# A mixture-of-experts layer: low parts taken two products later, down projections four units behind the gate, scaling in place, six buffers for product and cast

## The chip, the cores and the metric

The kernel runs on one core of a Trainium2 chip. The metric is the device time of one execution in microseconds (us); smaller is better. Three runs of the kernel before gave 784.27, 785.05 and 785.97 us.

## The reference

Eight batches of 512 tokens with 128 channels go through an attention block and then a mixture of experts, with a residual and a layer norm after each. Cut to what matters:

```python
# attention: k and v normalised per head; a d x d matrix per head in place of a softmax
kv  = einsum('bhqd,bhqe->bhde', k, v) / Q * temperature + attn_bias
att = einsum('bhqd,bhde->bhqe', q, kv) + x
x   = layernorm(x + gelu(att @ p1_w.T + p1_b) @ p2_w.T + p2_b + x)
# experts: 64 experts with 64 hidden units each, and one shared expert with 128
scores = sigmoid(x @ gate_w.T) + gate_bias        # best 4 of 8 groups, then the best 6 experts
comb   = normalised weights of the six, zero for the others
h      = silu(einsum('th,eih->eti', x, eg_w)) * einsum('th,eih->eti', x, eu_w)
routed = einsum('eti,ehi,te->th', h, ed_w, comb)
shared = (silu(x @ sg_w.T) * (x @ su_w.T)) @ sd_w.T
out    = layernorm(x + shared + routed)
```

All experts are computed for all tokens, and `comb` is zero for those that were not picked.

## The kernel before, in words

Everything lies with channels or hidden units on the 128 partitions and the 512 tokens of a batch along the free dimension. The hidden units of the experts are cut into 33 units of 128: unit 0 is the shared expert, units 1 to 32 hold two routed experts each. For precision a float32 matrix product is made of three matmuls: each operand is split into a high part (a cast to the matmul's own 32-bit format) and a low part (the value less its high part), and high x high, high x low and low x high are added up (`three`, L322).

A batch is 33 **steps**, one for each unit. What one unit goes through:

1. TensorE (PE): gate and up projections, three matmuls each, into one of two pairs of PSUM banks (`gate_up`, L340). The gate of step s waits for the Silu of the unit that last used the bank, the up projection for its product.
2. ScalarE (ACT): Silu of the gate (L582).
3. VectorE (DVE): product with the up projection, read from PSUM (L886).
4. GpSimd (POOL): product times the routing weights `comb` (L799); unit 0 needs none.
5. ACT: cast to the high part, `hid_hi` (L591), in the step after.
6. DVE: the low part, `hid_lo` = value less `hid_hi` (L900), both from SBUF.
7. PE: down projection, three matmuls that add into `y_ps` (`down`, L361).

Each engine works through its own list, written out step by step, and the engines meet by semaphores alone. Within a step a list has three places, AHEAD, AMID and BEHIND, and tables (`PE_AT`, `ACT_AT`, `DVE_AT`, `POOL_AT`) say at which of them a piece of other work stands. The other work is the attention, the first layer norm and the routing of the *next* batch, and the second layer norm of the batch *before*: batch b's experts and batch b+1's attention run side by side. The last batch has no next one.

The order of an engine's list in step s is: PE `gate_up(s)`, then a down projection; ACT Silu(s), then cast(s-1); DVE product(s), then low part(s-1). Every buffer of the chain (Silu, product, scaled value, high part, low part) is a ring of three. PE's down projection of unit s-3 stands in step s (`LAG` = 3); step 32 holds two, of units 29 and 30, and the last two stand in steps 0 and 1 of the next batch. Step 2 starts the next sum in `y_ps` with the residual (L358).

Between two batches stands one chain: DVE makes the routing weights of the next batch (`weigh`, L1111, at the end of step 32), PE transposes them (`turn_weights`, L466, in step 1 AMID), ACT copies them to `comb` (L596), and only then may POOL scale unit 1. Other pieces that are spoken of below: `q_proj` (step 3) and `kv_proj` (steps 1 and 2, L379) on PE; `sum_squares`, a chain of small Newton steps for inverse roots, and `normalise_kv` on DVE in steps 3 to 10; `rest_kn` (L979, step 11) on DVE, for which PE's `k_t_v` (L398, step 13) waits; `scale_ktv` and `add_ktv` (L985 to L1011, step 13) on DVE, which lead to `attend` on PE in step 16.

Batch 0, batch 7 and a loop over the two batches between (run three times) are each written out, so the program is long; each engine has its own loop.

Of the kernel before, what the change touches and what calls it, by code (L numbers as in the profile page):

```python
# [6 lines left out]
def post_ln_block(  # L7
# [31 lines left out]
    P = 128  # L39
# [16 lines left out]
    LAG = 3  # L56
    R = 3
    SPARE = (0, 18)


    ctx = ExitStack()
    with ctx:
# [12 lines left out]

        work = sb("work", [P, 3 * R, T])
        silu = [work[:, i, :] for i in range(R)]
        prod = [work[:, 2 * R + i, :] for i in range(R)]
        hid = [work[:, R + i, :] for i in range(R)]
# [59 lines left out]
        by_k, by_v = sb("by_k", [P, 2, P]), sb("by_v", [P, 2, P])  # L139
# [26 lines left out]
        hid_lo = [sb(f"hid_lo{i}", [P, T], f32r) for i in range(R)]  # L166
# [80 lines left out]
        def kn_part(t, part):  # L247
# [17 lines left out]
            split_x=(0, AHEAD), take_weights=(1, AMID), take_y=(1, BEHIND),  # L265
# [8 lines left out]
            rest_x=(1, AHEAD), add_bias_0=(1, AMID), add_bias_1=(3, AHEAD),  # L274
# [46 lines left out]
        def _(pe):  # L321
# [39 lines left out]
            def down(b, step):  # L361
                pe.wait_ge(s_hhi, chunks_done(b, step))
                pe.wait_ge(s_hlo, chunks_done(b, step))
                last = three(y_ps[:, :], *weights(2, step), hid_hi[step % R][:, :],
                             hid_lo[step % R][:, :], start=False, stop=(step == NS - 1))
# [203 lines left out]
            for step in range(NS - 2, NS):  # L569
                down(NB - 1, step)  # L570
# [4 lines left out]
        def _(act):  # L575

            def gate_act(b, side, first, step):
# [3 lines left out]
                wait(act, s_prod, chunks_done(b, step - R))  # L581
                act.activation(silu[step % R], banks(side, step)[0][:, :], ACT.Silu)\  # L582
                    .then_inc(s_silu, 1)

            def hidden_hi(b, step):
# [5 lines left out]
                act.copy(hid_hi[step % R][:, :], hid[step % R]).then_inc(s_hhi, 1)  # L591
# [135 lines left out]
            def batch(b, side, first, last):  # L727
                for step in range(NS):
# [3 lines left out]
                    if step >= 1:  # L732
                        hidden_hi(b, step - 1)
                    elif not first:
                        hidden_hi(b - 1, NS - 1)
# [617 lines left out]
```

## Time and profile before

| what | value |
|---|---|
| median of three runs | 785.05 us |
| the profiled execution, whole | 778.24 us |
| its span, first to last instruction | 776.5 us |
| mean granted TensorE clock | 0.979 |
| busy PE, DVE, ACT, POOL | 691.7, 647.6, 426.9, 424.8 us |

The first 65 us of the span load and split the weights and make batch 0's attention. Then a batch takes 88 to 91 us, the last one 71. In the views PE's matmul spans overlap: a 512-column matmul is drawn 0.39 to 0.40 us long, but the next one starts 0.23 us later. So after a wait the engine has in truth idled some 0.17 us longer than the bracket says. DVE's spans overlap a little too: the next instruction starts up to 0.09 us before the one ahead has ended.

### The profile page before, as it was taken

How to read it: one execution, taken by the hardware profiler on the slowest of the kernel's cores; microseconds unless marked ns; L12 is line 12 of the kernel's file. 1: busy time of each engine (PE TensorE's matmuls, PEld its weight loads, DVE VectorE, ACT ScalarE, POOL GpSimd, SP SyncE). 2: the span in 40 equal slices, each digit the busy share in tenths (PEclk: the TensorE clock that was granted, in tenths of full speed). 3: DMA queues.
4: the chain of work that ended last, by engine and by line, in shares of the span. 5: the costliest groups of instructions: out<-in, count | busy, mean ns of one | idle time of the engine just before them, and what ended most of it. 6: DMA issues, size and time to landing. Idle time of an engine off the chain costs nothing.

```text
span 776.5 us, 11479 instructions
## 1 busy us (share of the span) xinstructions
PE 691.7 (89%) x3049; PEld 538.9 (69%) x3049; DVE 647.6 (83%) x1253; ACT 426.9 (55%) x867; POOL 424.8 (55%) x287
## 2 busy tenths in 40 slices
PE   7669989897998889988998989978899979989994
PEld 6557667685776667766776767756677757768873
DVE  6888987979888997879888897879978898787675
ACT  4334457554774447554664548545475546655653
POOL 4535556546555465545555556534655455656662
PEclk8988999999999999999999999999999999999998
DMA  6320000000000000000000000100000000000000
GB/s 221 104 73 1 0 15 0 1 1 1 1 12 18 0 1 1 27 2 0 1 0 28 0 0 1 27 3 0 0 0 27 1 0 1 0 15 0 1 9 20
DMA packets 7159, 11.90 MB, mean 15 GB/s; under 512 B 576, under 2 KB 4672, under 8 KB 7104
## 3 DMA queue, kind: packets, MB, share of 16 engines
q1 hardware_dynamic: 6816, 11.04, 4.4%
q10 hardware_dynamic: 288, 0.30, 0.2%
q14 instruction: 42, 0.34, 0.2%
q8 instruction: 13, 0.21, 0.1%
HBM read 9.25 MB, written 2.10 MB: 15 GB/s over the span
## 4 chain that ended last, share of the span: by engine, by line
issue 57%; POOL 22%; DVE 8%; PE 8%; ACT 2%; POOLq 1%; DMA 1%; DVEq 0%; SPq 0%; ACTq 0%
POOL work L799 21%; POOL kn L803 1%; DVE tmp L945 1%; ACT hid_hi L591 1%; DVE work L886 1%; DMA xt<-x_t_in 1%; PE y_ps L324 1%; POOLq L795 1%; PE gate_ps L326 1%; PE gate_ps L325 1%; PE gate_ps L324 1%; PE up_ps L324 1%; DVE var L937 1%; PE up_ps L326 1%; PE up_ps L325 1%
## 5 line engine op out<-in xcount | busy, mean ns | idle before, releaser
L799 POOL TENSOR_TENSOR work<-work,comb 128x512 f32<-128x512 f32 x255 | 379.8, 1500 | 303.4 <-DVE work L886 277.3
L900 DVE TENSOR_TENSOR hid_lo<-work,hid_hi 128x512 fp32r<-128x512 f32 x264 | 258.0, 977 | 65.0 <-ACT hid_hi L591 63.8
L591 ACT CAST hid_hi<-work 128x512 fp32r<-128x512 f32 x264 | 164.0, 621 | 223.5 <-POOL work L799 216.5
L886 DVE TENSOR_TENSOR work<-work,up_ps 128x512 f32<-128x512 f32 x248 | 168.7, 680 | 20.7 <-PE up_ps L326 7.5
L582 ACT ACTIVATE work<-gate_ps 128x512 f32<-128x512 f32 x248 | 148.0, 597 | 40.5 <-PE gate_ps L326 39.9
L324 PE MATMUL y_ps<-hid_hi,moe_hi 128*128 128x512 f32 x264 | 110.6, 419 | 48.2 <-ACT hid_hi L591 33.4
L324 PEld LDWEIGHTS y_ps<-hid_hi,moe_hi 128*128 128x128 f32 x264 | 49.6, 188 | 83.8 <-ACT hid_hi L591 63.0
L326 PE MATMUL y_ps<-hid_hi,moe_lo 128*128 128x512 f32 x264 | 104.7, 397 | 0.0
L325 PE MATMUL y_ps<-hid_lo,moe_hi 128*128 128x512 f32 x264 | 103.6, 392 | 0.0
L324 PE MATMUL up_ps<-xn_hi,moe_hi 128*128 128x512 f32 x248 | 99.3, 401 | 1.2 <-DVE work L886 1.0
L324 PE MATMUL gate_ps<-xn_hi,moe_hi 128*128 128x512 f32 x248 | 98.6, 398 | 0.0
L326 PE MATMUL gate_ps<-xn_hi,moe_lo 128*128 128x512 f32 x248 | 98.1, 396 | 0.0
L326 PE MATMUL up_ps<-xn_hi,moe_lo 128*128 128x512 f32 x248 | 97.7, 394 | 0.0
L325 PE MATMUL gate_ps<-xn_lo,moe_hi 128*128 128x512 f32 x248 | 97.5, 393 | 0.0
L325 PE MATMUL up_ps<-xn_lo,moe_hi 128*128 128x512 f32 x248 | 97.4, 393 | 0.0
L324 PEld LDWEIGHTS up_ps<-xn_hi,moe_hi 128*128 128x128 f32 x248 | 46.6, 188 | 20.0 <-DVE work L886 11.2
L326 PEld LDWEIGHTS y_ps<-hid_hi,moe_lo 128*128 128x128 f32 x264 | 49.7, 188 | 11.5
L325 PEld LDWEIGHTS gate_ps<-xn_lo,moe_hi 128*128 128x128 f32 x248 | 46.9, 189 | 10.4
L325 PEld LDWEIGHTS y_ps<-hid_lo,moe_hi 128*128 128x128 f32 x264 | 49.9, 189 | 5.9
L326 PEld LDWEIGHTS gate_ps<-xn_hi,moe_lo 128*128 128x128 f32 x248 | 46.8, 189 | 10.3
L324 PEld LDWEIGHTS gate_ps<-xn_hi,moe_hi 128*128 128x128 f32 x248 | 46.9, 189 | 9.8
L326 PEld LDWEIGHTS up_ps<-xn_hi,moe_lo 128*128 128x128 f32 x248 | 46.7, 188 | 10.0
(179 smaller groups left out, 894.4 us busy)
## 6 DMA issues: line engine op xcount, KB each, us to landing
work<-moe_w_in SPq DMA_DIRECT2D x9, 704.0 KB, 4.1
xt<-x_t_in SPq DMA_DIRECT2D x8, 256.0 KB, 2.7
out<-z_out SPq DMA_DIRECT2D x8, 256.0 KB, 2.3
shared<-proj_in SPq DMA_DIRECT2D x1, 352.0 KB, 3.0
row<-rows_in ACTq DMA_DIRECT2D x1, 288.0 KB, 5.7
col<-cols_in ACTq DMA_DIRECT2D x1, 7.0 KB, 3.2
```

The source lines that it names most:

```text
L324: pe.matmul(out, w_hi, m_hi, start=start, stop=False)
L325: pe.matmul(out, w_hi, m_lo, start=False, stop=False)
L326: return pe.matmul(out, w_lo, m_hi, start=False, stop=stop)
L582: act.activation(silu[step % R], banks(side, step)[0][:, :], ACT.Silu)\
L591: act.copy(hid_hi[step % R][:, :], hid[step % R]).then_inc(s_hhi, 1)
L795: pool.wait_ge(s_prod, chunks_done(b, step))
L799: pool.tensor_tensor(hid[step % R], prod[step % R], comb[:, :], ALU.mult).then_inc(s_scaled, 1)
L803: pool.tensor_tensor(out, whole, hi, ALU.subtract).then_inc(done, 1)
L886: dve.tensor_tensor((hid if step == 0 else prod)[step % R], silu[step % R], banks(side, step)[1][:, :], ALU.mult).then_inc(s_prod, 1)
L900: dve.tensor_tensor(hid_lo[step % R][:, :], hid[step % R], hid_hi[step % R][:, :], ALU.subtract).then_inc(s_hlo, 1)
L937: last = dve.tensor_scalar(var[:, cols_of], ssq[:, cols_of], 1.0 / size, EPS, ALU.mult, ALU.add)
L945: last = dve.scalar_tensor_tensor(r, y, -0.5, y, ALU.mult, ALU.mult)
```

## The change

The low part of unit s-2, not s-1, stands behind product(s) (`LO_LAG` = 2). The down projection of unit s-4 stands in step s (`LAG` = 4); there is one in every step, also in step 32, and the last four stand in steps 0 to 3 of the next batch. The residual moves from step 2 to step 4, and ACT's copy of `y_ps` (`take_y`) from step 1 to step 3. GpSimd multiplies in place, in a ring of six that the product writes directly (`hid`); the high part has six buffers too, Silu and low part keep three. `hidden_lo` now waits for the down projection that last read its buffer, the product for the low part six units back; GpSimd's wait for the low part and the product's wait for the scaling are gone. `by_k` and `by_v` share room with another buffer, and `add_bias_0` goes one place back in step 1. No matmul, no cast and no elementwise operation is added or removed.

```diff
-    LAG = 3
-    R = 3
+    LAG = 4
+    S = 3
+    R = 6
+    LO_LAG = 2
...
-        prod = [work[:, 2 * R + i, :] for i in range(R)]
-        hid = [work[:, R + i, :] for i in range(R)]
+        work = sb("work", [P, S + R, T])
+        hid = [work[:, S + i, :] for i in range(R)]
...
+        def slot(side, step):
+            return (side * NS + step) % R
...
-            split_x=(0, AHEAD), take_weights=(1, AMID), take_y=(1, BEHIND),
+            split_x=(0, AHEAD), take_weights=(1, AMID), take_y=(3, BEHIND),
...
+                    if step == LAG:
+                        residual(b, side)
                     if step >= LAG:
-                        down(b, step - LAG)
-                    elif step < 2 and not first:
-                        down(b - 1, step + NS - 2)
-                    if step == NS - 1:
-                        down(b, NS - LAG)
-                    if step == 2:
-                        residual(b, side)
+                        down(b, side, step - LAG)
+                    elif not first:
+                        down(b - 1, 1 - side, NS + step - LAG)
...
-                wait(pool, s_hlo, chunks_done(b, step - R))
-                pool.tensor_tensor(hid[step % R], prod[step % R], comb[:, :],
-                                   ALU.mult).then_inc(s_scaled, 1)
+                k = slot(side, step)
+                pool.tensor_tensor(hid[k], hid[k], comb[:, :], ALU.mult).then_inc(s_scaled, 1)
...
-                    wait(dve, s_scaled, scaled_done(b, step - R) if step > R
-                         else scaled_done(b - 1, NS - R + step % R))
-                dve.tensor_tensor((hid if step == 0 else prod)[step % R], silu[step % R],
+                wait(dve, s_hlo, chunks_done(b, step - R))
+                dve.tensor_tensor(hid[slot(side, step)], silu[step % S],
                                   banks(side, step)[1][:, :], ALU.mult).then_inc(s_prod, 1)
...
-            def hidden_lo(b, step):
+            def hidden_lo(b, side, step):
                 dve.wait_ge(s_hhi, chunks_done(b, step))
-                dve.tensor_tensor(hid_lo[step % R][:, :], hid[step % R],
-                                  hid_hi[step % R][:, :], ALU.subtract).then_inc(s_hlo, 1)
+                k = slot(side, step)
+                wait(dve, s_down, chunks_done(b, step - S))
+                dve.tensor_tensor(hid_lo[step % S][:, :], hid[k], hid_hi[k][:, :], ALU.subtract)\
+                    .then_inc(s_hlo, 1)
...
-                    if step >= 1:
-                        hidden_lo(b, step - 1)
+                    if step >= LO_LAG:
+                        hidden_lo(b, side, step - LO_LAG)
                     elif not first:
-                        hidden_lo(b - 1, NS - 1)
+                        hidden_lo(b - 1, 1 - side, NS + step - LO_LAG)
```

On TensorE, around the end of a batch in the loop: the last up projection of step 32, then steps 0 and 1 of the next batch. `y_ps<-hid_hi` is the first matmul of a down projection (its number is the ring's buffer), `a_ps0` and `a_ps1` are step 0's gate and up. Before:

```order
L324 MATMUL up_ps1<-xn_hi1,moe_hi1 128x512
...
L324 MATMUL y_ps<-hid_hi2,moe_hi2 128x512
...
L324 MATMUL y_ps<-hid_hi0,moe_hi2 128x512
...
L324 MATMUL a_ps0<-xn_hi0,moe_hi0 128x512
...
L324 MATMUL y_ps<-hid_hi1,moe_hi2 128x512
...
L466 MATMUL a_ps2<-ident,comb_tok 128x128 x4
...
L324 MATMUL y_ps<-hid_hi2,moe_hi2 128x512
```

Now:

```order
L330 MATMUL up_ps1<-xn_hi1,moe_hi1 128x512
...
L330 MATMUL y_ps<-hid_hi1,moe_hi2 128x512
...
L330 MATMUL a_ps0<-xn_hi0,moe_hi0 128x512
...
L330 MATMUL y_ps<-hid_hi2,moe_hi2 128x512
...
L472 MATMUL a_ps2<-ident,comb_tok 128x128 x4
...
L330 MATMUL y_ps<-hid_hi3,moe_hi2 128x512
```

One down projection is gone from step 32, and those of steps 0 and 1 belong to units 29 and 30 where they belonged to units 31 and 32.

On VectorE, steps 4 and 5 of the second batch in the loop. `up_ps` marks a product, `hid_lo` a low part, `ssq` a sum of squares, `var` the first small step of the inverse roots. Before:

```order
L886 TENSOR_TENSOR work<-work,up_ps1 128x512 [waits scaled_done]
L900 TENSOR_TENSOR hid_lo0<-work,hid_hi0 128x512 [waits hid_hi_done]
L924 TENSOR_REDUCE ssq<-shared 128x64 [waits s_ksq]
...
L886 TENSOR_TENSOR work<-work,up_ps0 128x512 [waits scaled_done]
L937 TENSOR_SCALAR var<-ssq 128x128 [waits s_ksum]
L900 TENSOR_TENSOR hid_lo1<-work,hid_hi1 128x512 [waits hid_hi_done]
```

Now:

```order
L885 TENSOR_TENSOR work<-work,up_ps1 128x512 [waits hid_lo_done,up_ready,silu_done]
L900 TENSOR_TENSOR hid_lo2<-work,hid_hi2 128x512 [waits down_done,hid_hi_done]
L924 TENSOR_REDUCE ssq<-shared 128x64 [waits s_ksq]
...
L885 TENSOR_TENSOR work<-work,up_ps0 128x512 [waits hid_lo_done,up_ready,silu_done]
L937 TENSOR_SCALAR var<-ssq 128x128 [waits s_ksum]
L900 TENSOR_TENSOR hid_lo0<-work,hid_hi3 128x512 [waits down_done,hid_hi_done]
```

The instructions stand in the same places; only the unit of the low part is one older (unit 2 in step 4, where it was unit 3), and the waits differ.

## Rows read from the trace of the kernel before

**Rows 1.** The page, part 1: busy time, share of the span, instructions.

```profile
PE 691.7 (89%) x3049; PEld 538.9 (69%) x3049; DVE 647.6 (83%) x1253; ACT 426.9 (55%) x867; POOL 424.8 (55%) x287
```

**Rows 2.** The page, part 5: busy us, mean ns | idle before, its releaser.

```profile
L799 POOL TENSOR_TENSOR work<-work,comb 128x512 f32<-128x512 f32 x255 | 379.8, 1500 | 303.4 <-DVE work L886 277.3
L900 DVE TENSOR_TENSOR hid_lo<-work,hid_hi 128x512 fp32r<-128x512 f32 x264 | 258.0, 977 | 65.0 <-ACT hid_hi L591 63.8
L591 ACT CAST hid_hi<-work 128x512 fp32r<-128x512 f32 x264 | 164.0, 621 | 223.5 <-POOL work L799 216.5
L886 DVE TENSOR_TENSOR work<-work,up_ps 128x512 f32<-128x512 f32 x248 | 168.7, 680 | 20.7 <-PE up_ps L326 7.5
L582 ACT ACTIVATE work<-gate_ps 128x512 f32<-128x512 f32 x248 | 148.0, 597 | 40.5 <-PE gate_ps L326 39.9
```

**Rows 3.** By stretch, batch 4: DVE steps 5-12, 13-26, 27-32. PE, PEld, DVE, ACT, POOL.

```profile
438.53:460.81 22.28, 18.03 (x80) 13.32 (x79) 22.01 (x32) 9.46 (x17) 12.80 (x9) 1.00 0.00 0
460.81:496.07 35.26, 34.57 (x153) 26.68 (x152) 28.41 (x53) 24.37 (x56) 20.07 (x15) 1.00 0.00 0
496.07:514.32 18.25, 15.88 (x73) 12.32 (x72) 15.68 (x53) 8.05 (x17) 10.69 (x7) 1.00 0.13 31
```

**Rows 4.** PE in time, batch 3's end into batch 4: start us, us, instruction.

```profile
416.42 0.39 PE L324 MATMUL y_ps<-hid_hi,moe_hi 128*128 128x512 f32 x1
...
417.11 0.39 PE L324 MATMUL gate_ps<-xn_hi,moe_hi 128*128 128x512 f32 x1
...
418.16 0.50 PE L324 MATMUL up_ps<-xn_hi,moe_hi 128*128 128x512 f32 x1 [0.20 <-DVE work L886]
...
421.38 0.47 PE L324 MATMUL y_ps<-hid_hi,moe_hi 128*128 128x512 f32 x1 [1.55 <-DVE hid_lo L900]
...
424.33 0.47 PE L324 MATMUL y_ps<-hid_hi,moe_hi 128*128 128x512 f32 x1 [0.64 <-DVE hid_lo L900]
...
426.48 0.60 PE L466 MATMUL a_ps<-ident,comb_tok 128*128 128x128 f32 x4
...
428.32 0.39 PE L324 MATMUL gate_ps<-xn_hi,moe_hi 128*128 128x512 f32 x1
...
435.73 0.39 PE L324 MATMUL gate_ps<-xn_hi,moe_hi 128*128 128x512 f32 x1
```

**Rows 5.** DVE in time, from batch 3's end to batch 4, step 6.

```profile
424.55 0.69 DVE L1111 TENSOR_TENSOR comb_tok<-picked,top_inv 128x512 f32<-128x512 f32 x1
...
435.40 0.69 DVE L886 TENSOR_TENSOR work<-work,up_ps 128x512 f32<-128x512 f32 x1 [0.90 <-PE up_ps L326]
436.27 1.74 DVE L900 TENSOR_TENSOR hid_lo<-work,hid_hi 128x512 fp32r<-128x512 f32 x1 [0.18 <-ACT hid_hi L591]
...
438.53 0.67 DVE L886 TENSOR_TENSOR work<-work,up_ps 128x512 f32<-128x512 f32 x1
...
439.26 0.68 DVE L900 TENSOR_TENSOR hid_lo<-work,hid_hi 128x512 fp32r<-128x512 f32 x1
...
442.60 1.79 DVE L900 TENSOR_TENSOR hid_lo<-work,hid_hi 128x512 fp32r<-128x512 f32 x1
```

**Rows 6.** POOL in time, steps 5 and 6 of batch 4.

```profile
439.28 1.82 POOL L799 TENSOR_TENSOR work<-work,comb 128x512 f32<-128x512 f32 x1 [1.82 <-DVE work L886]
442.56 1.28 POOL L799 TENSOR_TENSOR work<-work,comb 128x512 f32<-128x512 f32 x1 [1.46 <-DVE work L886]
```

**Rows 7.** DVE in time, step 13 of batch 4.

```profile
462.73 1.12 DVE L900 TENSOR_TENSOR hid_lo<-work,hid_hi 128x512 fp32r<-128x512 f32 x1 [1.24 <-ACT hid_hi L591]
463.77 0.15 DVE L985 COPY k_tot<-a_ps 128x1 f32<-128x1 f32 x1
```

**Rows 8.** PE in time, steps 13 and 16 of batch 4.

```profile
459.18 1.20 PE L398 MATMUL a_ps<-kn 128*128 128x258 f32 x8 [0.98 <-DVE kn L979]
...
468.56 0.47 PE L324 MATMUL y_ps<-hid_hi,moe_hi 128*128 128x512 f32 x1 [0.34 <-DVE hid_lo L900]
```

**Rows 9.** DVE in time, first product of the loop's next round (batch 5).

```profile
516.29 0.69 DVE L886 TENSOR_TENSOR work<-work,a_ps 128x512 f32<-128x512 f32 x1 [2.49 <-ACT work L582]
```

More of the change, by code:

```diff
@@ L74, in post_ln_block @@
         moe_lo = [sb(f"moe_lo{m}", [P, NS * P], f32r) for m in range(3)]
[L76 to L79 removed]
+        work = sb("work", [P, S + R, T])
+        silu = [work[:, i, :] for i in range(S)]
+        hid = [work[:, S + i, :] for i in range(R)]
         stage = [work[:, 3 * i:3 * i + 3, :].rearrange("p a t -> p (a t)")[:, 0:PC * P]
@@ L138, in post_ln_block @@
         w1, w2, w3, kvm = [sb(f"w{i}", [P, P]) for i in range(4)]
-        by_k, by_v = sb("by_k", [P, 2, P]), sb("by_v", [P, 2, P])
+        by_k, by_v = [shared[:, 2 * i * P:2 * (i + 1) * P].rearrange("p (a c) -> p a c", a=2)
+                      for i in range(2)]
         m_t, m_b, tq = w1, w2, w3
@@ L165, in post_ln_block @@
         hid_hi = [sb(f"hid_hi{i}", [P, T], f32r) for i in range(R)]
-        hid_lo = [sb(f"hid_lo{i}", [P, T], f32r) for i in range(R)]
+        hid_lo = [sb(f"hid_lo{i}", [P, T], f32r) for i in range(S)]
         z = sb("z", [P, T])
@@ L359, in residual, with down @@
                 pe.matmul(y_ps[:, :], centre[:, :], xn_lo[side][:, :], start=False, stop=False)
-            def down(b, step):
+            def down(b, side, step):
                 pe.wait_ge(s_hhi, chunks_done(b, step))
                 pe.wait_ge(s_hlo, chunks_done(b, step))
-                last = three(y_ps[:, :], *weights(2, step), hid_hi[step % R][:, :],
-                             hid_lo[step % R][:, :], start=False, stop=(step == NS - 1))
+                last = three(y_ps[:, :], *weights(2, step), hid_hi[slot(side, step)][:, :],
+                             hid_lo[step % S][:, :], start=False, stop=(step == NS - 1))
                 last.then_inc(s_down, 1)
@@ L568, in _ @@
             batch(NB - 1, 1, False, True)
-            for step in range(NS - 2, NS):
-                down(NB - 1, step)
+            for step in range(NS - LAG, NS):
+                down(NB - 1, 1, step)
             turn_y(NB - 1)
@@ L580, in gate_act, with hidden_hi @@
                     act.wait_ge(s_wlo, len(PIECES) - 2)
-                wait(act, s_prod, chunks_done(b, step - R))
-                act.activation(silu[step % R], banks(side, step)[0][:, :], ACT.Silu)\
+                wait(act, s_prod, chunks_done(b, step - S))
+                act.activation(silu[step % S], banks(side, step)[0][:, :], ACT.Silu)\
                     .then_inc(s_silu, 1)
-            def hidden_hi(b, step):
+            def hidden_hi(b, side, step):
                 if step == 0:
@@ L590, in hidden_hi @@
                 wait(act, s_down, chunks_done(b, step - R))
-                act.copy(hid_hi[step % R][:, :], hid[step % R]).then_inc(s_hhi, 1)
+                k = slot(side, step)
+                act.copy(hid_hi[k][:, :], hid[k]).then_inc(s_hhi, 1)
             def take_weights(n):
@@ L792, in _, with scale @@
         def _(pool):
-            def scale(b, step):
+            def scale(b, side, step):
                 pool.wait_ge(s_prod, chunks_done(b, step))
@@ L814, in batch @@
                     if step >= 1 and not (last and step == NS - 1):
-                        scale(b, step)
+                        scale(b, side, step)
                     here = (step, BEHIND)
@@ L875, in product, with scale_last @@
                 dve.wait_ge(s_up, chunks_done(b, step))
[L876 to L886 removed]
+                if first and step == 0:
+                    dve.wait_ge(s_wlo, len(PIECES) - 1)
+                if first and step == S:
+                    dve.wait_ge(s_wlo, len(PIECES))
+                wait(dve, s_hlo, chunks_done(b, step - R))
+                dve.tensor_tensor(hid[slot(side, step)], silu[step % S],
                                   banks(side, step)[1][:, :], ALU.mult).then_inc(s_prod, 1)
[L889 removed]
+            def scale_last(b, side, step):
                 dve.wait_ge(s_prod, chunks_done(b, step))
@@ L1287, in _ @@
             batch(NB - 1, 1, False, True)
-            hidden_lo(NB - 1, NS - 1)
+            for step in range(NS - LO_LAG, NS):
+                hidden_lo(NB - 1, 1, step)
             dve.wait_ge(s["zsq"], NB)
```

24 lines of the change are left out of this document (8 added, 16 removed).

## The prediction

> **What bounds the kernel now.** I read the busy shares first: PE 89%, DVE 83%, ACT and POOL 55% [rows 1]. The reader is to see two engines near their limit. PE is one of them in a stricter sense: the three matmuls of a down projection start at 416.42 and the next gate at 417.11, 0.69 us for three or 0.23 each [rows 4]. No matmul is added or removed, so time can be won only where PE idles, and the question is where that is and who ends it.
>
> The costliest groups come next [rows 2]. POOL idles 277 us for products, ACT 216 us for POOL, and DVE 63.8 us for the cast that its low part needs. That last wait is what the change takes away: the low part asked for is one unit older.
>
> Then the stretches of one batch [rows 3]. In DVE's steps 5 to 12, 22.28 us long, DVE is busy 22.01 and PE 18.03: DVE sets the pace. In steps 13 to 26 PE is busy 34.57 of 35.26: PE sets it. In steps 27 to 32 PE is short again by 2.4 us. So DVE's waits for casts are of use only where they delay something that PE waits for in the first or third stretch.
>
> The timelines of these places come last. At the end of a batch PE waits twice for a low part (1.55 us at 421.38, 0.64 at 424.33) and then goes on to turn the routing weights at 426.48 [rows 4]; DVE made those weights ready at 424.55 + 0.69 = 425.24 [rows 5].
>
> One pattern rules DVE's own times. A low part is 0.68 us long where it starts just ahead of POOL's scaling (439.26, scaling from 439.28), and that scaling then takes 1.82. Where the scaling starts first (442.56, 1.28 us), the low part behind it (442.60) takes 1.79 [rows 5, 6]. The two never run together: whoever comes second waits for the other's whole instruction. A product, with one input in PSUM, keeps 0.68 on the mean [rows 2]. So a wait of DVE for a cast may, once removed, come back as a wait for POOL.
>
> **The change, part by part.** Times are those of the profiled execution, and batch 4 stands for all.
>
> *End of a batch.* Today step 32 has two down projections; the second, at 421.38, waits for the low part behind product 31. In the changed order that place on DVE holds low part 29, which PE wants only after step 0's gate and up. Step 32's up projection starts at 418.16; with 0.69 for three matmuls, 0.1 for the restart (an estimate) and 0.69 for the one down projection the step ends at 419.64. Step 0's six matmuls last until 421.02; PE waits 0.36 until 421.38, does one down projection (422.07) and gate and up of step 1 (423.45). Then it stands before the routing weights, ready at 425.24, and I add 0.1 for the handover (an estimate): 425.35, 1.9 us idle. So the stalls of 1.55 + 0.17 and 0.64 + 0.17 us (the bracket and what the drawn spans hide) make room for 0.36 + 1.9: idle time of PE goes from 2.53 to 2.26, almost nothing. What has moved is the turn itself, from 426.48 to 425.35.
>
> From there the jobs up to step 2's gate are the same three (turn, a down projection, `kv_proj`): 428.32 - 426.48 = 1.84 us, so the gate starts at 427.19. From step 2's gate to step 5's took 435.73 - 428.32 = 7.41 us. The changed order has one down projection more there (units 31, 32 and 0, where it was 0 and 1): + 0.69. Step 5's gate starts at 435.29, 0.44 earlier than today.
>
> *Step 4.* Product 4 started 435.40. Step 4's gate is step 5's less three groups of three, 435.73 - 2.07 = 433.66; so a product that is not late starts 1.74 after its gate [rows 4, 5]. Product 5 at 438.53 was 435.73 + 1.74 = 437.47 plus 1.06 late, because low part 3 waited for its cast and then for POOL (1.74 us). Low part 2 is long cast, and starts right behind the product, ahead of POOL: 0.68. ACT's copy of `y_ps`, now in step 3 behind the last down projection, holds the next Silu up by some 0.4 (one ACT job of 0.6 [rows 2] less 0.2 of slack, an estimate). Product 4 then starts at 435.29 - 2.53 (step 4 with the residual's two matmuls) + 1.74 + 0.4 = 434.90; product, low part and sum of squares take 3 x 0.68 = 2.04, to 436.94; product 5 at 435.29 + 1.74 = 437.03 is not late. That is 1.50 us earlier than 438.53.
>
> *Steps 5 to 12.* DVE is full. None of its waits there is for a cast; the low parts wait for POOL. With the same places in the list the stretch keeps its 22.3 us and shifts as a whole. PE's down projection in step s needed low part s-3, behind product s-2; now it needs s-4, at the same place on DVE. So the longer lag gives PE no more room here. Bounds: half a scaling per step either way, 8 x 0.64 = 5 us per batch if the phase between DVE and POOL slips; I take 0.
>
> *Steps 13 to 16.* PE's `k_t_v` waits for DVE's `rest_kn` (0.98 us before 459.18 [rows 8]), which shifts with the stretch. In step 13 DVE waited 1.24 us for a cast and 1.12 for the low part before `scale_ktv` could start at 463.77 [rows 7]. The wait goes, POOL's turn takes part of it back: I take half, 0.6. The down projection in step 16 idled 0.34 + 0.17 us for the low part at the end of that chain [rows 8]; 0.5 goes.
>
> *Steps 17 to 32.* PE has no hole that the change could close until step 32, so 0.
>
> *POOL in place, the rings, fewer waits.* The scaling still reads two inputs and writes one; I cost it at 1.28 when free. Nothing that these edits release was waited for last. Cost 0. The new wait of low part s for down projection s-3 (PE's step s+1) stands behind product s+2, whose up projection is in PE's step s+2, so it is always over; were it not, DVE's whole list would stand behind it. Cost 0.
>
> *The end.* After the last product DVE has one low part more ahead of the last one: + 0.7.
>
> *Sum.* Batches 1 to 6 start after an end of batch and have the full stretch: 6 x 1.50 = 9.0. Step 16 in seven batches: 3.5. Into batch 7, only idle time recovered at the end of batch 6: 0.3. The end: - 0.7. Together 12.1 us. At the start of a loop round DVE stands still for 2.49 us [rows 9]; I take the same 1.50 there. The profiled execution, 778.2 with its span of 776.5, would become 766.1. The runs' median is 6.8 above it; 785.05 - 12.1 = **773.0 us**.
>
> The Trainium skill, "SBUF — State Buffer", section "Who interferes with whom", says that a VectorE instruction with two SBUF inputs contends with a GpSimd instruction that reads SBUF, that the one issued first holds the shared ports for its whole instruction, and that issue order decides who blocks. The trace agrees: 1.79 against 0.68, 1.82 against 1.28 [rows 5, 6]. The rule speaks against this change: a low part that waits for nothing is issued ahead of the scaling each time. By it the time is that of the rival "slower" below if the scaling is what the rest hangs on, and the sum above if it isn't.
>
> **The rivals.** *More.* The 1.9 us before the turn go as well. For it: DVE has 63.8 us of waits to lose [rows 2], 8 per batch, and if it came 1.9 us earlier to the routing weights, PE would not stop. Against it: DVE is nearly full in the stretch before (15.68 of 18.25 [rows 3]). Seven ends: 12.1 + 13.3 = 25.4, **760 us**.
>
> *Nothing.* Each wait for a cast becomes a wait for POOL. For it: the two sides' order above; the PE idle at the end of a batch only changes its name. Against it: POOL is busy 55% [rows 1] and idles beside step 4. **785 us**.
>
> *Slower.* The low part always goes first, so each scaling takes 1.82 instead of 1.50 on the mean [rows 2, 6]: 255 x 0.32 = 82 us on POOL. It counts where the loop product, scaling, cast, Silu of the unit after next, its product decides: 0.68 + 0.54 + 1.28 + 0.62 + 0.60 + 0.24 of handovers (estimate) = 3.96 us for two units, while PE gives 18 matmuls x 0.23 = 4.14. Only 0.18 is to spare, and any other job of ACT between eats it. If it decides in a quarter of the steps, 20 us are lost against 12 won: **793 us**. Against it: a mean of 1.50 between 1.28 and 1.82 says that two in five come second today already, and PE is full in the longest stretch.
>
> **How the numbers follow.** Forecast 0.45, more 0.25, nothing 0.14, slower 0.16. The forecast's own range is 768 to 778. About 0.2% (1.6 us) can be told from no change. Faster is the first two and a third of "nothing": 0.75; same 0.09; slower 0.16. The range 755 to 787 leaves out 0.06 below (more than the 1.9) and 0.13 above.
>
> **What would show it.** In the profile after, PE's two waits for low parts at the end of a batch are gone and one of about 2 us stands before the turn of the routing weights; DVE's 63.8 us for casts are near 0; product 5 starts less than 0.3 us after the place 1.74 behind its gate; steps 5 to 12 still take 22 us; the hole in step 16 is gone. Scalings at a mean near 1.8 with ACT's wait for POOL well above 216 us would point to the slower case; no wait before the turn to the bigger gain. I am wrong if product 5 is no earlier against the batch's start, or if steps 5 to 12 change their length.

## The result and the profile after

| what | before | after |
|---|---|---|
| median of the runs compared (range) | 784.66 (784.12 to 785.97) | 759.84 (758.98 to 760.55) |
| the profiled execution | 778.24 | 759.67 |
| its span | 776.5 | 757.9 |

The changed kernel takes 0.968 of the time, 95% interval 0.966 to 0.970: 24.8 us less, where the forecast was 12.1 less. 18.6 us of it are to be seen between the two profiled executions. The other 6.2 stand in no trace: before's profiled execution was a quick one of its kernel (778.24 against a median of 784.66), after's is at its median. So the rows account for 18.6 us.

The page of the kernel after, part 1 (busy us, share of the span, instructions), against [rows 1]:

```profile
PE 682.6 (90%) x3049; PEld 543.6 (72%) x3049; DVE 640.6 (85%) x1253; ACT 428.6 (57%) x867; POOL 455.8 (60%) x287
```

Its part 5, the same groups as in [rows 2] (busy us, mean ns | idle before, its releaser):

```profile
L804 POOL TENSOR_TENSOR work<-work,comb 128x512 f32<-128x512 f32 x255 | 410.7, 1618 | 254.4 <-DVE work L885 250.4
L596 ACT CAST hid_hi<-work 128x512 fp32r<-128x512 f32 x264 | 164.2, 622 | 199.4 <-POOL work L804 195.4
L900 DVE TENSOR_TENSOR hid_lo<-work,hid_hi 128x512 fp32r<-128x512 f32 x264 | 242.8, 920 | 0.0
L885 DVE TENSOR_TENSOR work<-work,up_ps 128x512 f32<-128x512 f32 x248 | 169.4, 683 | 71.0 <-ACT work L586 62.1
```

DVE's 63.8 us of waits for casts are 0.0. But DVE now waits 62.1 us for a Silu ahead of a product, where the same products had 20.7 us of idle time in all, 7.5 of it for an up projection. The scaling is longer (1618 ns, it was 1500).

By stretch, batch 4, DVE's steps 5 to 12 and 13 to 26, which answer to the first two of [rows 3] (22.28 and 35.26 us):

```profile
427.68:449.88 22.20, 19.05 (x85) 14.35 (x84) 22.06 (x31) 10.17 (x18) 12.89 (x10) 1.00 0.00 0
449.88:484.25 34.37, 34.09 (x155) 27.39 (x153) 30.43 (x54) 24.33 (x56) 23.19 (x15) 1.00 0.00 0
```

PE in time, batch 3's end into batch 4, which answers to [rows 4]: step 32's up and down projection, step 0's down projection, step 1's gate, the turn of the routing weights, `kv_proj_0`, the gates of steps 2 and 5, and `k_t_v` in step 13.

```profile
408.38 0.39 PE L330 MATMUL up_ps<-xn_hi,moe_hi 128*128 128x512 f32 x1
...
409.06 0.39 PE L330 MATMUL y_ps<-hid_hi,moe_hi 128*128 128x512 f32 x1
...
411.22 0.47 PE L330 MATMUL y_ps<-hid_hi,moe_hi 128*128 128x512 f32 x1
...
411.99 0.39 PE L330 MATMUL gate_ps<-xn_hi,moe_hi 128*128 128x512 f32 x1
...
415.14 0.66 PE L472 MATMUL a_ps<-ident,comb_tok 128*128 128x128 f32 x4 [1.61 <-DVE comb_tok L1111]
...
417.13 0.38 PE L385 MATMUL a_ps<-proj_hi,x_hi 128*128 128x256 f32 x1 [0.63 <-DVE x_lo L906]
...
417.94 0.39 PE L330 MATMUL gate_ps<-xn_hi,moe_hi 128*128 128x512 f32 x1
...
426.04 0.39 PE L330 MATMUL gate_ps<-xn_hi,moe_hi 128*128 128x512 f32 x1
...
448.25 1.20 PE L404 MATMUL a_ps<-kn 128*128 128x258 f32 x8 [0.98 <-DVE kn L979]
```

The waits for low parts, 1.55 and 0.64 us, are gone, and two others stand there: 1.61 us for the routing weights, as forecast, and 0.63 for `x_lo`, which the forecast did not have. DVE in time around them (routing weights, `x_lo`, product 5, low part 3), and the scaling of unit 5 on POOL:

```profile
414.40 0.69 DVE L1111 TENSOR_TENSOR comb_tok<-picked,top_inv 128x512 f32<-128x512 f32 x1
...
416.21 0.68 DVE L906 TENSOR_TENSOR x_lo<-xt,x_hi 128x512 fp32r<-128x512 f32 x1
...
427.68 0.69 DVE L885 TENSOR_TENSOR work<-work,up_ps 128x512 f32<-128x512 f32 x1 [0.46 <-ACT work L586]
...
428.42 0.69 DVE L900 TENSOR_TENSOR hid_lo<-work,hid_hi 128x512 fp32r<-128x512 f32 x1
...
428.45 1.81 POOL L804 TENSOR_TENSOR work<-work,comb 128x512 f32<-128x512 f32 x1 [0.67 <-DVE work L885]
```

**Where PE stood still.** One count holds for all kernels of this study. For each pair of matmuls that follow each other I take the time between their starts less the pitch that the shape has without a wait (0.23 us for 512 columns, 0.12 for 256, 0.11 for fewer), and add what is over 0.06 us, by PE's step. The span less this sum lies between 683 and 687 us in every one of the 14 kernels of the tables, so a change of the time is a change of PE's holes. Where the granted clock is 0.50 a 512-column matmul starts 0.43 us behind the last one instead of 0.23, and the 0.20 us too much count as a hole: 4.6 of the 37.2 us under 32-3 before and 5.4 of the 36.0 after are such. In us, all eight batches together (the end and start of a batch are steps 32 to 3):

| kernel | 32-3 | 4-7 | 8 | 9-13 | 14-17 | 18-31 | all | span |
|---|---|---|---|---|---|---|---|---|
| before | 37.2 | 0 | 8.6 | 29.7 | 5.0 | 10.4 | 90.9 | 776.5 |
| after | 36.0 | 0 | 0.5 | 29.3 | 0.6 | 6.8 | 73.3 | 757.9 |

Steps 32 to 3 gave 1.2 us, step 8 gave 8.1. The hole in step 8, PE in time, before (batch 4; with what the drawn spans hide 1.03 is 1.20), and the cast of the unit that this down projection takes, unit 5:

```profile
444.54 0.47 PE L324 MATMUL y_ps<-hid_hi,moe_hi 128*128 128x512 f32 x1 [1.03 <-ACT hid_hi L591]
...
441.13 0.62 ACT L591 CAST hid_hi<-work 128x512 fp32r<-128x512 f32 x1 [1.85 <-POOL work L799]
```

The same place after, without a bracket:

```profile
433.66 0.47 PE L330 MATMUL y_ps<-hid_hi,moe_hi 128*128 128x512 f32 x1
```

The bracket names ACT's cast, but a down projection waits for cast and low part, and the cast had ended at 441.75, 2.8 us before. The low part of unit 5, second behind POOL's scaling, ran from 442.60 to 444.39 [rows 5], and PE starts 0.15 us later. So it is in all 58 holes before a down projection in the trace of before: the low part ended 0.14 to 0.15 us ahead of PE's start, the cast 0.87 us or more. The holes that a low part ended are 57.8 us before and 20.9 after; in exchange PE's holes before the turn of the routing weights went from 2.0 to 15.2 us, and those before `kv_proj` from 0.4 to 11.3.

What closed this hole is found on the way to it. From product 5 to `k_t_v` DVE sets the pace, and that stretch kept its length: 459.18 - 438.53 = 20.65 us before [rows 5, 8], 448.25 - 427.68 = 20.57 after. What became shorter is the way from step 5's gate to product 5: 438.53 - 435.73 = 2.80 us before [rows 4, 5], 427.68 - 426.04 = 1.64 after. So 1.16 of the 1.2 us are product 5, which is no longer late.

### The profile page after: what moved, and what is told of

Its sections match the earlier page's. It is cut to its first block, busy times and chain, and to the rows that moved or that the text cites. A ratio compares the mean times of both kernels' runs of the same rounds, so it can differ in the third digit from the quotient of the medians.

```text
span 757.9 us, 11307 instructions
## 1 busy us (share of the span) xinstructions
PE 682.6 (90%) x3049; PEld 543.6 (72%) x3049; DVE 640.6 (85%) x1253; ACT 428.6 (57%) x867; POOL 455.8 (60%) x287
## 4 chain that ended last, share of the span: by engine, by line
PE 27%; issue 26%; POOL 26%; DVE 14%; ACT 4%; DVEq 1%; DMA 1%; POOLq 0%; ACTq 0%; SPq 0%
POOL work L804 25%; PE y_ps L330 3%; PE y_ps L332 3%; PE y_ps L331 3%; PE gate_ps L330 2%; PE gate_ps L331 2%; PE up_ps L332 2%; PE gate_ps L332 2%; PE up_ps L331 2%; PE up_ps L330 2%; DVE hid_lo L900 2%; DVE work L885 2%; DVE tmp L945 1%; POOL kn L807 1%; DVE tmp L947 1%
## 5 line engine op out<-in xcount | busy, mean ns | idle before, releaser
L804 POOL TENSOR_TENSOR work<-work,comb 128x512 f32<-128x512 f32 x255 | 410.7, 1618 | 254.4 <-DVE work L885 250.4
L596 ACT CAST hid_hi<-work 128x512 fp32r<-128x512 f32 x264 | 164.2, 622 | 199.4 <-POOL work L804 195.4
L900 DVE TENSOR_TENSOR hid_lo<-work,hid_hi 128x512 fp32r<-128x512 f32 x264 | 242.8, 920 | 0.0
L885 DVE TENSOR_TENSOR work<-work,up_ps 128x512 f32<-128x512 f32 x248 | 169.4, 683 | 71.0 <-ACT work L586 62.1
L330 PE MATMUL y_ps<-hid_hi,moe_hi 128*128 128x512 f32 x264 | 108.3, 410 | 17.1 <-ACT hid_hi L596 17.1
L331 PE MATMUL up_ps<-xn_lo,moe_hi 128*128 128x512 f32 x248 | 97.6, 393 | 0.0
L332 PEld LDWEIGHTS y_ps<-hid_hi,moe_lo 128*128 128x128 f32 x264 | 49.6, 188 | 11.3
L331 PEld LDWEIGHTS up_ps<-xn_lo,moe_hi 128*128 128x128 f32 x248 | 46.9, 189 | 10.7
L331 PEld LDWEIGHTS gate_ps<-xn_lo,moe_hi 128*128 128x128 f32 x248 | 46.9, 189 | 10.5
L332 PEld LDWEIGHTS gate_ps<-xn_hi,moe_lo 128*128 128x128 f32 x248 | 46.9, 189 | 10.3
```

Source lines behind the costliest of these rows:

```text
L330: pe.matmul(out, w_hi, m_hi, start=start, stop=False)
L331: pe.matmul(out, w_hi, m_lo, start=False, stop=False)
L332: return pe.matmul(out, w_lo, m_hi, start=False, stop=stop)
L596: act.copy(hid_hi[k][:, :], hid[k]).then_inc(s_hhi, 1)
L804: pool.tensor_tensor(hid[k], hid[k], comb[:, :], ALU.mult).then_inc(s_scaled, 1)
L885: dve.tensor_tensor(hid[slot(side, step)], silu[step % S], banks(side, step)[1][:, :], ALU.mult).then_inc(s_prod, 1)
```

## The experiments

All were timed beside the kernel before, whose median was 782.37 us beside e1 to e4, 780.05 beside e5 to e8 and 782.84 beside e9 to e12; a difference between kernels of different groups, and one against the changed kernel, which was timed beside a median of 784.66, is uncertain by as much as these differ. Ratios are to the kernel before. This is the count of PE's holes for each, in the columns of the table above:

| kernel | 32-3 | 4-7 | 8 | 9-13 | 14-17 | 18-31 | all | span |
|---|---|---|---|---|---|---|---|---|
| e1 before again | 39.6 | 0 | 8.0 | 29.6 | 5.0 | 10.3 | 92.4 | 779.4 |
| e2 rings only | 46.1 | 0 | 7.5 | 29.3 | 4.9 | 9.7 | 97.6 | 783.3 |
| e3 down later | 50.7 | 0 | 0.4 | 36.0 | 2.1 | 10.3 | 99.5 | 784.4 |
| e4 low part later | 24.5 | 15.2 | 7.5 | 15.3 | 14.2 | 30.6 | 107.4 | 792.3 |
| e5 boundary | 25.6 | 0.4 | 0.9 | 29.4 | 0.6 | 6.7 | 63.6 | 747.2 |
| e6 cast later | 25.7 | 0 | 0 | 27.2 | 0.6 | 2.6 | 56.2 | 740.6 |
| e7 both | 14.1 | 0 | 1.1 | 28.0 | 0.6 | 2.6 | 46.4 | 729.7 |
| e8 short scaling | 19.9 | 0 | 0 | 0 | 0.6 | 1.9 | 22.4 | 705.7 |
| e9 lag without cast | 35.8 | 0 | 0.4 | 26.9 | 0.6 | 6.2 | 69.8 | 754.9 |
| e10 written out | 23.8 | 0 | 0.6 | 29.3 | 0.6 | 5.3 | 59.5 | 744.9 |
| e11 both, written out | 7.4 | 0 | 1.1 | 27.6 | 0.6 | 1.8 | 38.6 | 722.0 |
| e12 kv later | 13.3 | 0 | 0.3 | 29.4 | 0.6 | 2.6 | 46.2 | 730.5 |

**The kernel before, once more.** No edit.

> The kernel before, unchanged, profiled a second time. Theory (odd execution): the profiled execution of 778.24 us was an unusually quick one; this profile takes 783 to 787 us like the timed runs, and the 6 us lie in a few places (the loop's turns, with a lower granted clock behind them). Rival (constant offset): the profile again shows 777 to 780 us while the timed runs are at 785.

781.08 us, ratio 0.999 (0.996 to 1.002). Its profiled execution took 781.11 where the first took 778.24, so it came out between theory and rival. From batch 0's product 5 on to batch 7's the two traces agree within 0.2 us (624.0 and 623.9), so the difference doesn't lie at the loop's turns; the first product 5 is at 82.6 where it was at 80.8, and product 32 to the end takes 13.3 where it took 12.0. Runs of this kernel lie between 776.8 and 786.7; the time is 1.7 us above the span in each.

**The change in parts.** The first kernel undoes both lags and keeps the rings of six, the scaling in place and the down projections spread over the end of a batch; the other two undo one lag each.

```diff
 e2: both undone
-    LAG = 4
+    LAG = 3
-    LO_LAG = 2
+    LO_LAG = 1
-  take_y=(3, BEHIND)
+  take_y=(2, BEHIND)
 e3: the low part alone put back
-    LO_LAG = 2
+    LO_LAG = 1
 e4: the down projection alone put back
-    LAG = 4
+    LAG = 3
-  take_y=(3, BEHIND)
+  take_y=(2, BEHIND)
```

> The kernel after with both lags back (down projections three units behind, low part one product later), so only the rings, scaling in place, the dropped waits and the single down projection in step 32 are left. Theory (the two lags make the gain): 780 to 787 us, DVE's waits for casts near 64 us as before. Rival (rings and dropped waits make it): 758 to 768 us.

> The kernel after with the low part one product later again (its ring stays three, so it may wait briefly for a down projection), down projections four behind. Theory (the low part's place frees DVE, the longer lag only keeps PE from waiting for it): most of the gain is gone, 774 to 786 us, DVE still waits 50 us or more for casts, steps 4, 13, 20 and 25 as long as before. Rival (PE's longer lag makes the gain): 758 to 766 us.

> The kernel after with down projections three units behind again, low part still two products later. Theory (the two belong together): PE now needs the low part that stands behind the product of the step just before, it can run hardly ahead of DVE, and its waits for low parts rise to over 100 us: 785 to 815 us, slower than before. Rival (the low part's place alone makes the gain): 758 to 768 us.

Measured: 783.22 (ratio 1.001, 0.998 to 1.003), 783.65 (1.003, 1.000 to 1.006) and 790.44 (1.009, 1.006 to 1.013). All three rivals fall: neither the rings nor the down projection's lag alone brings anything, the low part's alone costs 0.9%, and only the two lags together bring the gain. The waits say why (engine and line, waited for: us, times, longest). Down projection later, low part not:

```profile
DVE hid_lo L900 <- ACT hid_hi L596: 61.9, 68, 1.5
...
PEld up_ps L330 <- DVE work L885: 30.7, 44, 1.5
```

DVE still stands before the cast, its products come late, and PE, no longer held by its down projections, is held by the up projection's bank. Step 8's hole is gone here too (0.4), but nothing is won by it: product 5 of batch 4 stands 1.66 us behind its gate because that gate itself comes later (19.60 us behind the last up projection of the batch before; 17.66 in the changed kernel), and steps 9 to 13 and the start of a batch have larger holes (36.0 and 50.7, 14.5 of these from the lower clock). Low part later, down projection not:

```profile
PE y_ps L330 <- ACT hid_hi L596: 40.5, 32, 2.4
...
PE y_ps L330 <- DVE hid_lo L900: 27.1, 37, 1.4
```

DVE is free of the casts, and product 5 stands 1.63 us behind its gate, where it is 2.69 with both lags undone, so the low part's place alone brings product 5 in time. PE pays: it asks for a low part that is now made one product later (in batch 4 holes in steps 7, 15, 20 and 23, among others). The first of the two lines names the cast for the same reason as above. Step 7 of batch 4, the down projection and the low part that it takes:

```profile
453.38 0.47 PE L330 MATMUL y_ps<-hid_hi,moe_hi 128*128 128x512 f32 x1 [1.90 <-ACT hid_hi L596]
...
451.46 1.77 DVE L900 TENSOR_TENSOR hid_lo<-work,hid_hi 128x512 fp32r<-128x512 f32 x1
```

The low part ends at 453.23, 0.15 us ahead; its cast had been ready at 448.46. The holes that a low part ended are 82.8 us here, where the theory had over 100, and 20.9 in the changed kernel: this is what the down projection's longer lag is for. The 7.5 us in step 8 are mostly (5.3) the lower clock, which in batches 0, 2, 4 and 6 falls there; they are not the hole of the kernel before.

**The work at the start of a batch, later.** The changed kernel with the turn behind the down projection and the kv projections behind one more.

```diff
-  turn_weights=(1, AMID), kv_proj_0=(1, BEHIND), kv_proj_1=(2, AMID)
+  turn_weights=(1, BEHIND), kv_proj_0=(2, AMID), kv_proj_1=(2, BEHIND)
-  square_kv_0=(2, BEHIND), square_kv_1=(3, BEHIND)
+  square_kv_0=(3, AMID), square_kv_1=(4, AHEAD)
-  add_bias_0=(1, BEHIND), add_bias_1=(3, AHEAD)
+  add_bias_0=(2, BEHIND), add_bias_1=(3, AMID)
```

> The changed kernel with PE's work at the start of a batch set later: the turn of the routing weights behind step 1's down projection instead of ahead of it, the two kv projections one place later each, and the work of ACT and DVE that follows them one place later too. Theory: at the start of a batch PE stands still only because it asks for DVE's results too early. The waits in step 1 are 1.78 us for the routing weights and 0.9 us for x_lo in the middle of a loop round, 1.78 and 3.49 us at its turn, where a lower granted clock follows in step 2. With down projections set ahead of both, about 0.7 and 0.9 us go per batch, and at the turn more: 1 to 1.5 us in each of seven batches, 749 to 754 us against 759.8 of the changed kernel. Rival: the chain of DVE from the last product through the routing weights sets the start of step 2 in any case, and PE only waits elsewhere: 757 to 762.

749.37 us, ratio 0.960 (0.955 to 0.965): 10.5 us less than the changed kernel, as the theory had it. Of 36.0 us of holes 25.6 are left. PE in time at the same place (batch 4), where the turn has no wait any more:

```profile
410.25 0.47 PE L330 MATMUL y_ps<-hid_hi,moe_hi 128*128 128x512 f32 x1 [0.65 <-DVE hid_lo L900]
411.23 0.66 PE L472 MATMUL a_ps<-ident,comb_tok 128*128 128x128 f32 x4
```

**The cast later.** One kernel sets cast, low part and down projection back by one unit; the other only the latter two.

```diff
 e6
-    LAG = 4
+    LAG = 5
-    LO_LAG = 2
+    LO_LAG = 3
+    HI_LAG = 2
-                    if step >= 1:
-                        hidden_hi(b, side, step - 1)
+                    if step >= HI_LAG:
+                        hidden_hi(b, side, step - HI_LAG)
 e9: as e6, but
+    HI_LAG = 1
```

> The changed kernel with ACT's cast two units behind its Silu instead of one (HI_LAG = 2), the low part three (LO_LAG = 3) and the down projection five (LAG = 5). Theory: in the changed kernel DVE waits 71 us for a Silu that stands on ACT behind a cast that waits for POOL (ACT 195 us); with the cast one unit older this wait goes, and where DVE sets the pace (steps 5 to 12) a part of it is won: 750 to 756 us, DVE's wait for Silu under 25 us. Rival: DVE and POOL take turns and DVE's list is full there (busy 22.0 of 22.3 us), so the wait only comes back as a wait for POOL: 757 to 762 us, steps 5 to 12 at 22 us.

> The changed kernel with the low part three products later (LO_LAG = 3) and the down projection five units behind the gate (LAG = 5), but ACT's cast left one unit behind its Silu. It tells which part of the kernel with the later cast (742.2 us) brings its gain. Theory cast: ACT's own order holds Silu behind a cast that waits for POOL, and only a later cast frees it: 756 to 762 us, ACT's wait for POOL near 195 us. Rival distance: it is one more unit of slack between DVE and PE that counts: 740 to 750 us.

742.24 us (0.951, 0.945 to 0.956), more than the theory had, and 759.63 (0.972, 0.966 to 0.977). So it is the cast: one more unit of distance between DVE and PE alone gives nothing (759.63 against 759.84). The waits of the first:

```profile
ACT work L587 <- PE gate_ps L333: 179.0, 158, 5.6
...
DVE work L887 <- ACT work L587: 26.6, 39, 1.3
```

and of the second:

```profile
ACT hid_hi L597 <- POOL work L806: 189.9, 165, 2.7
...
DVE work L887 <- ACT work L587: 54.0, 58, 2.5
```

In the first ACT waits for gates, the head of the chain; in the second for POOL, as in the changed kernel. DVE's wait for Silu in the first is 26.6 us, where the theory had under 25. The place was not where I expected it: steps 5 to 12 keep their 22.22 us, as the rival said. The gain lies at the start of the batch (36.0 to 25.7; the turn's wait of 1.78 is 0.7) and in steps 18 to 31 (6.8 to 2.6).

**Both edits.** The tables of the one and the lags of the other.

> Both edits together: the work at the start of a batch set later, and the cast, low part and down projection one unit later. If the two waits are independent, their gains add up: 742 to 752 us. If DVE's list sets the pace in both places, 755 to 762 us.

733.35 us, ratio 0.939 (0.934 to 0.944). The single gains against the changed kernel, 10.5 and 17.6, add up to 28.1; it is 26.5. So the gains add up nearly, as the first sentence had it, but the time is below both of its ranges, since the later cast alone brought more than was expected of it.

**A shorter scaling.**

```diff
-                pool.tensor_tensor(hid[k], hid[k], comb[:, :], ALU.mult)
+                pool.tensor_tensor(hid[k][:, 0:P], hid[k][:, 0:P], comb[:, 0:P], ALU.mult)
```

> The changed kernel with POOL's scaling cut to 128 of 512 columns; the other three quarters of each unit are left unscaled. It prices the turns that DVE's low part and POOL's scaling take at their inputs. Theory: in steps 5 to 12 DVE is full only because a low part that comes second stands still for POOL's instruction (1.79 against 0.68 us). With a scaling of some 0.5 us the mean low part falls from 920 to 700 to 760 ns, steps 5 to 12 from 22.2 to 18 to 20 us, where PE (18.0 busy) sets them, and the time is 725 to 742 us. Rival: DVE's own work fills the stretch, and the low parts' waits lie in slack: 752 to 760 us, steps 5 to 12 above 21 us.

707.27 us, ratio 0.905 (0.900 to 0.911), further down than the theory. Steps 5 to 12 of batch 4:

```profile
399.33:416.11 16.78, 16.78 (x76) 13.79 (x75) 16.64 (x31) 9.88 (x18) 6.97 (x9) 1.00 0.00 0
```

PE is busy for all of 16.78 us, and its 29.3 us of holes in steps 9 to 13 are 0.0. With this the low part's mean is 731 ns (it was 920). The scaling's length, through the turns that it takes with DVE and through the chain behind it (the run does not part the two), is thus the largest cost left, up to 52.6 us, and no lag reaches it: 27 to 29 us of holes in steps 9 to 13 stand in each other kernel from e5 on.

**The loop written out.** The changed kernel, and the one with both edits, with six batches one behind the other.

```diff
-            with pe.Fori(1, NB - 1, 2) as b:
+            for b in range(1, NB - 1, 2):
 (the same on ACT, POOL and DVE)
```

> The changed kernel with the six batches of the loop written out one behind the other, so that no engine turns a loop round. It prices the loop's turns: products 32 to the next batch's product 0 take DVE 6.7 us at a turn and 4.0 elsewhere, and batches that begin with a turn are 4.4 to 4.9 us longer. Theory: all batches take 86.1 us, 2 x 4.6 = 9 us go: 748 to 753 us. Rival: the longer program costs as much in fetching its instructions: 757 to 770 us.

> The kernel with both edits (work at the start of a batch later; cast, low part and down projection one unit later), its six batches written out. Two turns cost it 2.6 us each (85.1 against 82.45 us): 727 to 730 us if nothing else comes with them, above 733 if the longer program costs something.

748.48 us (0.957, 0.953 to 0.961) and 723.53 (0.925, 0.921 to 0.929): 11.4 and 9.8 us less. In the first, product 32 to product 0 takes 3.90 to 3.93 us in every batch (6.67 and 6.81 at turns), and batches from product 5 to product 5 take 85.50 to 85.88 where they took 86.1 and, across a turn, 90.5 and 91.0. The first is as the theory had it. The second won more than the 2 x 2.6 us that its turns were priced at, and is the fastest kernel of the study that scales every unit in full.

**The kv projections later still.** On the kernel with both edits:

```diff
-  kv_proj_0=(2, AMID), q_proj=(3, AMID), kv_proj_1=(2, BEHIND)
+  kv_proj_0=(2, BEHIND), q_proj=(3, BEHIND), kv_proj_1=(3, AMID)
-  add_bias_0=(2, BEHIND), add_bias_1=(3, AMID), sum_squares_0=(3, BEHIND)
+  add_bias_0=(3, AHEAD), add_bias_1=(3, BEHIND), sum_squares_0=(4, AHEAD)
```

> The kernel with both edits and the two kv projections, with what follows them on ACT and DVE, one place later still. At a loop's turn PE waits 2.7 us for x_lo in step 2. Theory: with a down projection set ahead, PE has work while it waits and 0.7 us go at each of two turns and 0.3 elsewhere: 729 to 732 us. Rival: DVE starts its round 2.6 us late, so the wait only moves to the next gate, and the inverse roots of k, now later, hold k_t_v in step 13: 733 to 742 us.

732.46 us, ratio 0.936 (0.932 to 0.940); the interval overlaps that of the kernel with both edits, so this is inconclusive. One turn's batch took 86.23, the other 84.52, where it was 85.01 and 85.21.

## Why the prediction was right in direction and short in size

**Right.** The 1.9 us before the turn of the routing weights came (1.61 and 0.17 hidden), the two waits for low parts went, product 5 stands 1.64 us behind its gate (427.68 against 426.04, not late by the forecast's 1.74), steps 5 to 12 kept their length (22.20), DVE's wait for casts is 0.0, and PE's hole in step 16 closed. The tail lost 0.6 where 0.7 was forecast. That one lag alone brings nothing is not in the forecast; e3 and e4 show it.

The forecast's sum, piece by piece, beside the two traces (span against span, us, rounded; less than 0 is a gain):

| stretch | forecast | measured |
|---|---|---|
| last up projection of a batch to step 5's gate | -2.9 (6 x 0.44, 0.3) | +0.3 |
| step 5's gate to product 5 | -6.4 (6 x 1.06) | -7.7 |
| product 5 to `k_t_v` | 0 | -0.5 |
| `k_t_v` to step 17's gate | -3.5 | -4.7 |
| step 17's gate to the last up projection; in batch 7 from product 5 | 0 | -6.6 |
| set-up, batch 0's start, the end | +0.7 | +0.7 |
| together | -12.1 | -18.6 |

**Wrong: "Steps 17 to 32. PE has no hole that the change could close until step 32, so 0".** It gave 6.6 us, and is the largest term that the sum had wrong. Three kinds of small holes shrank. The last up projection waited for a product (the bracket of 0.20 us at 418.16 [rows 4]; counted with what the spans hide it is 0.47); after, at 408.38, it has no bracket. That is 0.4 to 0.5 us in each of batches 1 to 6, 2.7 in all. The small holes in steps 17 to 31 of these batches lost 2.0 us. In batch 7, which has no next batch and which "batch 4 stands for all" left out, PE waited for low parts in steps 25, 27 and 31, of which these two are the longer:

```profile
751.59 0.47 PE L324 MATMUL y_ps<-hid_hi,moe_hi 128*128 128x512 f32 x1 [0.53 <-ACT hid_hi L591]
760.55 0.47 PE L324 MATMUL y_ps<-hid_hi,moe_hi 128*128 128x512 f32 x1 [0.41 <-ACT hid_hi L591]
```

After, batch 7 has no hole in steps 17 to 31; 1.8 us are gone. Neither lag alone closes them (18-31 in the table, e2 to e4); which wait of DVE held the last up projection is not taken apart further. The prediction's own row had PE short by 2.4 us in steps 27 to 32 [rows 3], and its sum left that out.

**Wrong: the offset, "The runs' median is 6.8 above it".** The sum was made for a profiled execution and carried over to the median as if the 6.8 us belonged to the kernel. They belonged to that one execution: after's stands 0.2 us under its median. This is 6.2 of the 24.8 us. These two terms, 6.6 and 6.2, are together the 12.7 us by which the forecast was short.

**Half wrong: "6 x 1.50 = 9.0" at the start of a batch.** The 1.50 was 0.44 for step 5's gate and 1.06 for a product 5 that is no longer late. The second half came as forecast, 1.16 us in each of batches 1 to 6, and PE has it back as step 8's closed hole. The first half did not come: step 5's gate stands 426.04 - 408.38 = 17.66 us behind the last up projection, where it was 17.57 and was forecast 17.13. The turn was 0.43 earlier than forecast (415.14 - 408.38 = 6.76 us against 7.19), but then `kv_proj_0` waited 0.63 and 0.17 us for `x_lo`, which stands on DVE behind the routing weights, a product and a low part. I had carried over "the same three jobs, 1.84 us" (they took 2.80) from a trace in which PE reached them later than their operand. Into batch 5, at a turn of the loop, the same waits are 1.59 and 3.46 us; from product 5 to product 5 the batches that end in the two turns (into batches 3 and 5) gained 0.6 and 1.5 us only (91.1 to 90.5 and 92.4 to 91.0), where those between gained 2.5 (88.6 to 86.1). Setting the jobs later gave 10.5 us (e5), and no turns 11.4 (e10).

That the term as a whole, with 0.3 for batch 7 and product 5 to `k_t_v`, came near (9.3 forecast, 7.9 measured) is luck in part: batch 0 gained 0.8 at product 5 too, and the first entry into the loop gained 2.7 us, while the two turns lost 3.4 up to step 5's gate. PE's idle time at the end of a batch, forecast 2.53 to 2.26, counted 3.22 to 2.92 in batch 4, was near for the same kind of reason: the 0.36 us ahead of step 0's down projection did not come, and 0.80 for `x_lo` did.

**Right, too: "So the longer lag gives PE no more room here".** In steps 9 to 13 the holes stay (29.7 to 29.3), since DVE's pace rules; step 8's is product 5's lateness, as shown above. The lag is needed elsewhere: without it PE waits for the later low parts (e4).

**The rivals.** "More" named 760 us, but by luck: the stop before the turn, which it had go, stayed at 1.78. "Nothing" and "slower" did not come. The scaling's mean is 1618 ns, not 1820, and ACT's wait for POOL fell from 216.5 to 195.4. Something of their mechanism is there all the same: the wait that took the place of the one removed is DVE's for a Silu, 62.1 us. In 22 cases, 13.7 us together, that Silu stands on ACT straight behind a cast that waited for POOL; others wait for a gate or stand behind other work of ACT. What the cast's place costs as a whole, e6 against e9 prices at about 17 us. The Trainium skill, "SBUF — State Buffer", section "Who interferes with whom", has the order of issue decide whether VectorE or GpSimd waits for the other's whole instruction. The rows agree that they take turns (0.69 us for the low part at 428.42; 1.81 for the scaling that starts 0.03 us behind it). But I took that rule to mean here that the low part goes first each time, and the scaling's mean of 1618 ns, between 1.28 and 1.82 us, shows that it goes first only in part of the cases.

## To carry to other kernels

Where one engine sets the time, list every one of its holes in a whole period and in the periods that differ, the first and the last, with the releaser of each, and price a change as the holes that close and those that open. The earlier start of another engine is found again where the first engine next has to wait for it, here three steps on: count it there, and once. Where an instruction waits for two others, look up when each of them ended: here the bracket named a cast that was long done. And price a change between two runs, or between two traces, not from a trace to a run. A producer's and a consumer's distance belong together: setting only one of them back moved the wait to the other engine, both together took most of it out (PE's holes for low parts: 82.8 us with the low part alone later, 20.9 with both). And ask of each in-order list what stands behind an instruction that waits: here a cast one place later was worth more than one more unit of slack.

## Not expected of the hardware

At a turn of the loop PE idles twice, and then runs slowly. PE in time, the kernel after, into batch 5: the turn of the routing weights, `kv_proj_0`, the first two matmuls of step 2's gate, and the gate of step 3.

```profile
501.09 0.66 PE L472 MATMUL a_ps<-ident,comb_tok 128*128 128x128 f32 x4 [1.59 <-DVE comb_tok L1111]
...
505.92 0.58 PE L385 MATMUL a_ps<-proj_hi,x_hi 128*128 128x256 f32 x1 [3.46 <-DVE x_lo L906]
...
507.36 0.63 PE L330 MATMUL gate_ps<-xn_hi,moe_hi 128*128 128x512 f32 x1
507.79 0.63 PE L331 MATMUL gate_ps<-xn_lo,moe_hi 128*128 128x512 f32 x1
...
511.71 0.39 PE L330 MATMUL gate_ps<-xn_hi,moe_hi 128*128 128x512 f32 x1
```

By stretch, the same place (the column behind POOL is the granted clock):

```profile
505.00:510.40 5.40, 4.48 (x15) 3.91 (x16) 2.65 (x6) 1.72 (x4) 1.58 (x1) 0.50 0.00 0
510.40:514.00 3.60, 3.60 (x18) 3.05 (x18) 2.47 (x5) 1.22 (x3) 1.68 (x1) 0.95 0.00 0
```

0.50 is the 1.2 GHz level. PE had waited 1.59 us at 501.09 and then 3.46 us up to 505.92, and step 2's matmuls start 0.43 us apart and are drawn 0.63 us long, step 3's 0.39 again. In batch 4, where the same two waits are 1.61 and 0.63 us, the clock stays at 1.00. So the long wait at the turn costs more than its length here: another 2.2 us in batch 5, and 1.9 in batch 3.

A turn of the loop costs DVE 2.7 us between two products (6.67 against 4.00), and six batches written out cost nothing that these runs show. The set-up and the tail of the kernel before vary by 3 us between its two traces, and the granted clock with them: up to batch 0's product 5 (from 55.0 us on) it is 0.82 in the first and 0.75 in the second, from the last product on 0.77 and 0.60. Over the 41 executions of the kernel before that stand beside e1 to e12 the two go together as well: 776.8 to 777.4 us at a mean granted clock of 0.979 or more (four), 783.9 to 786.7 at 0.969 or less (six). Which of the two is the cause, and why executions differ in it, stays open.
